# First stage of a decoder layer: another order of the work in the gaps of its recurrence

## The chip, the core and the metric

The kernel runs on one core of one Trainium2 chip. A core has five engines that run side by side, each through its own queue in order: TensorE (PE, matmuls; its weight loads show as PEld), VectorE (DVE), ScalarE (ACT), GpSimd (POOL) and SyncE (SP, here only DMAs). They wait for each other by semaphores. The metric is the device time of one execution in microseconds (us); lower is better.

## What is computed

One decoder layer on x, 16 sequences of 256 steps with 256 channels: a first stage with 16 heads of 64, a recurrence with two states S and R, then cross-attention, then a layer of experts, each followed by a layer norm. The change touches only the first stage. Its recurrence, for each head and each step:

```python
kn = k_t / max(norm(k_t), 1e-12)
r = clip(v_t - kn @ S, -1, 1)
S = a_t[:, None] * S
S = S + b_t * outer(kn, v_t - kn @ S)
R = aR_t[:, None] * R
R = R + g_t * outer(kn, r - kn @ R)
o = S.T @ q_t + R.T @ q_t
```

The decays a and aR, the gates b and g and the q, k, v are projections of the layer-normed input.

## The kernel before

The first stage (`delta_stage`, L67) works on *units*: half the heads (8) of one sequence, so 32 units. The recurrence is done in four chunks of 64 steps (c = 0 to 3); inside a chunk it is a triangular system, which is inverted ahead of time for the whole unit. One *period* (`unit_period`, written once for each engine) takes three units at a time: the recurrence of unit u0, the preparation of unit u1 (Gram products, their masks, the inversion), and the projections of unit u2. There are 31 periods; 28 of them are a loop (`Fori`) of 14 turns with two periods each, the others stand outside. Each engine has the loop in its own program and jumps back 13 times.

The recurrence of a chunk on PE is `s2_ks` (L355, from the second chunk on), `s2_u` (L365), `s2_pred` (L375), `s2_w` (L387), `s2_up` and `s2_out` (L398 to L418). In between, DVE makes the right-hand sides and the residuals (`s2_rhs`, `s2_res` with the clip at L926 to L931) and the new state (`s2_state`), and ACT copies u, w and the output out of PSUM. While one of them works, PE has a *gap*. There are 19 gaps, 4 in the first chunk (after u, pred, w, out) and 5 in each other one (after ks, u, pred, w, out). The table `FILL` (L45) says what of the preparation and of the projections goes into which gap, for PE, ACT and DVE alike; each engine does its part of an entry at its own place in the period. A number 0 to 15 is a Gram entry: 0 to 7 the products for S (bank 0 and 1 in turn, masked by DVE at L870), even numbers from 8 on the products for R (masked at L875), odd ones a turn of the keys through the identity (L315, copied out by ACT). `P0` to `P0 + 8` are the projections of u2 (decays, keys, the keys' norms, the gates). All of these share two PSUM banks, `pj[0]` and `pj[1]`; `SCAN` is a scan along time on DVE (L825), KEYS, KEYS_R and COLS multiply keys by decays on DVE, YMEAN to XVAR are the layer norms, WO the output projection.

The inversion (`s1_invert`, L879) is a substitution on DVE in blocks of 32: a setup (a transpose, a scaling and a memset), 31 steps of two instructions (L902, L905), then a transpose into x_blk (L909), a transpose into xt_all (L912) and four copies of it into the Gram tile (L916). `STEPS` (L50) says up to which step the substitution has come after which gap; what is left comes behind the last gap. The setup waits for copies of the diagonal blocks by POOL. The *join* (L330) then puts the 32-blocks together to 64-blocks with two sets of matmuls on PE (L338, L347), each evicted by ACT (L680, L687); between the two sets PE makes half of the queries of u2 (`s1_q`). u0 of the next period needs the join of this one: its first `s2_u` waits for the evictions (t2_neg) and for all four copies (xt_ready).

Of the kernel before, what the change touches and what calls it, by code (L numbers as in the profile page):

```python
# [33 lines left out]
C = 64  # L34
# [32 lines left out]
def delta_stage(nc, hold, dr, x1_dram):  # L67

    with ExitStack() as ctx:
# [5 lines left out]
        def sem(name):  # L75
# [54 lines left out]
        xt_all = kc[:, :, :, :, :].rearrange("p s j c t -> p (s j c t)")[:, 0:HALF * HALF].rearrange("p (b t) -> p b t", t=HALF)  # L130
# [15 lines left out]
            "xt_turned": 1, "xt_ready": 4, "t1_neg": 4,  # L146
# [59 lines left out]
        def _(pe):  # L206
# [42 lines left out]
            def s1_project(u, h, b, n, free):  # L249

                kind, g = n // 2, n % 2
                if kind == 0:
                    proj(u, h, bank(u, g, free[g], after("xn_ready", b, 1)), wa, g)
                elif kind == 1:
                    proj(u, h, bank(u, 2 + g, after("a_exp", u, 2 * g + 2)), wr, g)
                elif kind == 2:
                    proj(u, h, bank(u, 4 + g, free[2 + g]), wk, g)
                elif kind == 3:

                    bk = bank(u, 6 + g, after("k_copied", u, g + 1), after("ksq_ready", u, 2))  # L260
                    pe.matmul(bk[:, :], head_sum[:, :], ksq[:, g, :], start=True, stop=True).then_inc(S["s1_full"], 1)
                elif g == 0:
                    s1_gate(u, h, bank(u, 8, after("n2_clamped", u, 1)))
# [18 lines left out]
            def s1_gram(u, h, i, free):  # L282
# [6 lines left out]
                if i < 2:  # L289
                    free = free[i]  # L290
                elif i < 10:
                    free = after("g_masked", u, i - 1)
                else:
                    free = after("kcn_ready", u, 2 * c) if i % 2 else after("g_masked", u, 8 + c)
                need = {0: [after("kc_ready", u, 1), after("qrs_ready", u, 1), after("kr_ready", u, 2)],
# [34 lines left out]
            def join(u, h, free, between=lambda g: None):  # L330
# [10 lines left out]
                between(0)  # L341
                for g in range(2):
                    bk = bank(u, g, after("t1_neg", u, 2 * g + 2), after("xt_ready", u, 2))
# [6 lines left out]
                between(1)  # L350
# [1751 lines left out]
```

## Time and profile before

| | |
|---|---|
| runs | 4530.3, 4543.1, 4544.34 us |
| median | 4543.1 us |
| the profiled execution | 4544.22 us, of which the span from the first to the last instruction 4542.5 us |
| PE busy | 3966.6 us (87%) |
| DVE busy | 2703.9 us (60%) |
| ACT busy | 1735.3 us (38%) |
| POOL busy | 415.6 us (9%) |
| first stage | its 31 periods from 133 to 2824 us of the span |

The profile is of one execution. Busy is the time in which an engine has at least one instruction at work; the idle time of an engine stands with the instruction behind it, together with what ended it, and "issue" means that nothing the profile shows was waited for. Blocks of matmuls overlap a little with their neighbours, so that a block's length is somewhat more than the distance from its start to the next one's. The granted clock is a share of TensorE's full 2.4 GHz; in the records it is 1.00 or 0.50 (1.2 GHz), and a mean over a stretch lies between.

### The profile page before, as it was taken

The numbers are of one execution on the slowest core, as the hardware profiler recorded it, in microseconds if no ns is written. First come the engines' busy times: TensorE is split into PE (matmuls) and PEld (weight loads), VectorE is DVE, ScalarE is ACT, GpSimd is POOL, SyncE is SP. The second block draws the span as 40 slices with busy tenths as digits, with TensorE's granted clock in tenths as the row PEclk, the third lists the DMA queues.
The fourth block names the chain that finished last, engine by engine and source line by source line (L and its number), as shares of the span: only waits on it lengthen the run. The fifth ranks groups of instructions, "written<-read, shape, count | busy, mean of one in ns | idle before, by whom it ended". The sixth has DMA issues, their size and how long they took to land. (4 is left out here: it accounts for less than half of the span.)

```text
span 4542.5 us, 121318 instructions
## 1 busy us (share of the span) xinstructions
PE 3966.6 (87%) x50142; PEld 3044.9 (67%) x50142; DVE 2703.9 (60%) x6183; ACT 1735.3 (38%) x4067; POOL 415.6 (9%) x793
## 2 busy tenths in 40 slices
PE   5888888888888888888888887699999998989996
PEld 4677777777767777767777776566666666656653
DVE  4777767766776776777677676344444443212224
ACT  3433433443343343344334332255555554112224
POOL 0010001001001100100100110000000000400004
PEclk9999899999999989999999998899999999899998
DMA  1000000000000000000000000300000001411113
GB/s 64 5 9 2 9 9 2 9 9 3 9 2 9 9 2 9 9 2 9 9 2 9 7 2 7 136 20 18 18 18 16 18 18 65 165 53 45 47 45 103
DMA packets 71468, 113.93 MB, mean 25 GB/s; under 512 B 7552, under 2 KB 59392, under 8 KB 68992
## 3 DMA queue, kind: packets, MB, share of 16 engines
q1 hardware_dynamic: 64896, 90.39, 5.8%
q0 software_dynamic: 6144, 16.79, 1.2%
q8 instruction: 396, 6.49, 0.6%
q14 instruction: 32, 0.26, 0.0%
HBM read 67.57 MB, written 39.58 MB: 24 GB/s over the span
## 5 line engine op out<-in xcount | busy, mean ns | idle before, releaser
L1081 POOL COPY XB<-gram 32x128 f32<-32x128 f32 (+1 forms) x640 | 287.3, 449 | 2492.6 <-DVE gram L870 2337.2
L905 DVE TENSOR_TENSOR XB<-XB,tmp 128x31 f32<-128x31 f32 (+15 forms) x992 | 340.6, 343 | 34.0
L1360 ACT ACTIVATE x_sc<-x_sc,x_mx 128x256 f32<-128x256 f32 x512 | 253.7, 497 | 277.9 <-DVE x_mx L1428 277.9
L902 DVE TENSOR_TENSOR tmp<-NB,XB 128x31 f32<-128x31 f32 (+15 forms) x992 | 339.4, 342 | 30.8
L1428 DVE CUSTOM_DVE_ANT_0 x_sc<-x_ps_s,x_am 128x256 f32<-128x256 f32 x512 | 186.5, 421 | 266.5 <-PE x_ps_s L1273 266.4
L302 PE MATMUL pj<-big,kc 64*64 64x192 f32 x2048 | 209.8, 337 | 80.0 <-DVE gram L870 68.3
L407 PE MATMUL ps_out<-gram,u_sb 64*64 64x64 f32 x2048 | 253.8, 225 | 0.0
L408 PE MATMUL ps_out<-gram,w_sb 64*64 64x64 f32 x2048 | 253.6, 224 | 0.0
L405 PE MATMUL ps_out<-big,st 64*64 64x64 f32 x1536 | 231.8, 248 | 22.1 <-ACT w_sb L702 21.6
L406 PE MATMUL ps_out<-big,st 64*64 64x64 f32 x1536 | 220.6, 225 | 0.0
L302 PEld LDWEIGHTS pj<-big,kc 64*64 64x64 f32 x2048 | 147.7, 139 | 107.3 <-issue 95.6
L870 DVE TENSOR_TENSOR gram<-pj,mask 128x384 f32<-128x384 f32 x256 | 138.2, 555 | 132.3 <-PE pj L302 125.8
L1976 DVE COPY f_xtok<-f_ps_o 128x256 f32<-128x256 f32 x71 | 30.2, 425 | 313.3 <-PE f_ps_o L1728 313.3
L694 ACT ACTIVATE big<-ps_out 128x256 f32<-128x256 f32 x128 | 49.5, 387 | 412.2 <-PE ps_out L408 412.2
L407 PEld LDWEIGHTS ps_out<-gram,u_sb 64*64 64x64 f32 x2048 | 187.5, 140 | 0.0
L408 PEld LDWEIGHTS ps_out<-gram,w_sb 64*64 64x64 f32 x2048 | 187.0, 140 | 0.0
L245 PE MATMUL pj<-xn,w_a 128*128 128x256 f32 x512 | 165.7, 480 | 20.3 <-DVE xn L810 20.3
L620 ACT ACTIVATE sp<-pj,a_bias 128x256 f32<-128x256 f32 x256 | 107.5, 471 | 191.1 <-PE pj L245 191.1
L672 ACT ACTIVATE v<-ps_out 128x256 f32<-128x256 f32 x128 | 48.6, 379 | 343.2 <-PE ps_out L324 343.2
L324 PE MATMUL ps_out<-w_v,xv 128*64 128x256 f32 x1024 | 158.1, 432 | 20.5 <-ACT big L694 17.5
L875 DVE TENSOR_TENSOR gram<-pj,mask 128x512 f32<-128x512 f32 x128 | 88.5, 692 | 142.3 <-PE pj L308 142.3
L338 PE MATMUL pj<-NB,gram 32*32 32x32 f32 x4096 | 87.0, 207 | 98.0 <-DVE NB L909 98.0
(255 smaller groups left out, 9708.3 us busy)
## 6 DMA issues: line engine op xcount, KB each, us to landing
xd_scratch<-x_zeros SPq DMA_DIRECT2D x1, 9088.0 KB, 39.1
f_xtok<-xd_scratch SPq DMA_DIRECT2D x71, 128.0 KB, 2.1
yd_scratch<-f_xtok SPq DMA_DIRECT2D x71, 128.0 KB, 1.7
xin<-in_xT SPq DMA_DIRECT2D x16, 256.0 KB, 4.4
y<-in_xT SPq DMA_DIRECT2D x16, 256.0 KB, 3.0
x_scratch<-x SPq DMA_DIRECT2D x16, 256.0 KB, 3.0
x_x<-x_scratch SPq DMA_DIRECT2D x16, 256.0 KB, 3.1
x_cx<-in_ctxT SPq DMA_DIRECT2D x16, 256.0 KB, 3.1
```

Of the source, the lines that this page charges most:

```text
L245: mm = pe.matmul(to[:, jj * T:(jj + 1) * T], w[:, k, J * P:(J + 1) * P], xn[:, k, :], start=k == 0, stop=k == KT - 1)
L302: mm = pe.matmul(bk[r:r + C, jj * W3:(jj + 1) * W3].rearrange("p (m t) -> p m t", m=3), kc[r:r + C, 0, j, c, 1:SEG], big[h][r:r + C, KR_S: ...
L324: mm = pe.matmul(ps_out[par * C:(par + 1) * C, 1, :, :].rearrange("p j t -> p (j t)"), xv[:, k, c * C:(c + 1) * C], wv[:, k, (h * 2 + par) ...
L405: pe.matmul(o, st[r:r + C, old, 0, j, :], big[h][r:r + C, QR_S, j, c, 1:SEG], start=True, stop=False)
L406: pe.matmul(o, st[r:r + C, old, 1, j, :], big[h][r:r + C, QR_R, j, c, 1:SEG], start=False, stop=False)
L407: pe.matmul(o, u_sb[r:r + C, j, :], G[h][r:r + C, 0, c, j, 2 * C:W3], start=c == 0, stop=False)
L408: mm = pe.matmul(o, w_sb[r:r + C, j, :], G[h][r:r + C, 1, c, j, C:2 * C], start=False, stop=True)
L902: dve.tensor_tensor(t, NB[:, s + 1:HALF, s:s + 1].to_broadcast([P, n, m]), XB[:, s:s + 1, 0:m].to_broadcast([P, n, m]), ALU.mult).then_inc ...
L905: dve.tensor_tensor(XB[:, s + 1:HALF, 0:m], XB[:, s + 1:HALF, 0:m], t, ALU.subtract).then_inc(inv, 1)
L1081: pool.tensor_copy(dv[rows, s, cs, :, :], G[h][rows, s, cs, :, half * HALF:half * HALF + HALF]).then_inc(S["diag"], 1)
L1360: act.activation(sc[:, h % SB, qt, :], sc[:, h % SB, qt, :], ACT.Exp, scale=-1.0, bias=mx[:, h % SB, qt:qt + 1], accum_out=sums[:, h % SB, ...
L1428: dve.tensor_tensor_reduce(sc[:, slot, qt, :], ps_s[par][:, qt, :], am[i][:, qt, :], -1.0, 3.0e38, ALU.add, ALU.min, mx[:, slot, qt:qt + 1 ...
```

## The change

All of it is order and waits; each engine's operations stay the same in number and shape, but for two copies that go to another engine.

- `FILL` is written anew. The Gram products begin in the first gap (0 and 1 with P0 and P0 + 1) and are through in gap 10; P0 + 2 and P0 + 3 move to gap 5, the two scans to gaps 5 and 6, the projections of the keys to gaps 10 and 11, their norms to 12 and 14, the gates to gap 15. Gaps 8, 9, 13 and 16 to 18 have nothing for PE (before: 11, 14 and 18).
- Each Gram product and each projection now waits for the one that had its bank before (`taken`, `emptied`), in whatever order they come; before, the waits were written for one order.
- `STEPS`: the setup and two steps of the substitution come in gap 9 (third chunk), 5 steps are done after gap 10, 9 after 12, 15 after 13, 18 after 15, and 13 stay behind the last gap. Before, the setup came in gap 11 and 25 steps were done by gap 18.
- The tail of a period: PE makes the first queries, the first set of the join, the other queries, the second set. ACT copies the even rows of xt_all (0-31 and 64-95) into the Gram tile, between the two sets of evictions; DVE copies only the odd ones. xt_all now lies in the second half of kc alone. u0's first matmul waits for ACT's evictions, which stand behind these copies.
- The work on u2 that ACT and DVE did in the tail moves: the exponentials of the decays to gaps 15 and 17, the normed keys (NORM) to DVE's gap 14, one inverse to gap 15, the gates' last step to gap 18. The queries' scaling (QUERIES_S, QUERIES_R) moves from DVE's tail into gap 0 of the next period. KEYS is divided: its first product, KEYS_P, moves into the tail, the second, KEYS_S, stays in gap 0. COLS for S moves from gap 2 to gap 0, its part for R (COLS_R) stays in gap 2; KEYS_R moves from gap 1 to 3. The four copies of the queries now come in another order, three of them behind the join's evictions.

The core of the diff:

```diff
-SCAN, KEYS, KEYS_R, COLS, YMEAN, YVAR, XMEAN, XVAR, WO, P0 = range(200, 210)
-FILL = [(P0, KEYS), (P0 + 1, YMEAN, KEYS_R), (P0 + 2, COLS), (P0 + 3, YVAR),
-        (XMEAN, 0, 1), (2, 3, SCAN), (4, 5, 6), (7, 8, SCAN), (9, 10, XVAR),
-        (11, 12), (13, 14, 15), (), (WO,), (P0 + 4,),
-        (), (P0 + 5,), (P0 + 6, P0 + 7), (P0 + 8,), ()]
-
-STEPS = {11: 0, 12: 4, 13: 8, 14: 12, 15: 15, 16: 18, 17: 21, 18: 25}
+SCAN, NORM, COLS, QUERIES_R, KEYS_R, COLS_R, YMEAN, YVAR, XMEAN, XVAR, WO = range(200, 211)
+EXPS_S, EXPS_R, KC_S, GATED, LN, QUERIES_S, KEYS_P, KEYS_S, TAKE_Y, V3, WO3, Q0, Q1, JOIN_A, JOIN_B = range(240, 255)
+EVICT_A, EVICT_B, TURNED_EVEN, Q_S0, Q_S1, Q_R0, Q_R1 = range(260, 267)
+P0 = 220
+
+FILL = [(COLS, QUERIES_S, KEYS_S, P0, P0 + 1, 0, QUERIES_R, YMEAN, 1),
+        (2, 3),
+        (YVAR, 4, 5, XMEAN, COLS_R),
+        (KEYS_R, 6, 7),
+        (8,),
+        (9, 10, 11, P0 + 2, P0 + 3, SCAN, 12),
+        (XVAR, SCAN),
+        (13, 14),
+        (),
+        (),
+        (15, P0 + 4),
+        (P0 + 5,),
+        (P0 + 6,),
+        (),
+        (P0 + 7, WO, NORM),
+        (EXPS_S, P0 + 8, KC_S),
+        (),
+        (EXPS_R,),
+        (GATED,)]
+STEPS = [0, 0, 0, 0, 0, 0, 0, 0, 0, 2, 5, 5, 9, 15, 15, 18, 18, 18, 18]
+PE_TAIL = (V3, WO3, Q0, JOIN_A, Q1, JOIN_B)
+ACT_TAIL = (Q_S0, V3, EVICT_A, TURNED_EVEN, EVICT_B, Q_S1, Q_R0, Q_R1)
...
                 gaps = iter(FILL)
-                free = [after("t2_neg", u0, 2), after("t2_neg", u0, 4), after("g_masked", u1, 3 * NC),
-                        after("kcn_ready", u1, 2 * NC)]
-                if u2 is not None:
-                    gram_free = [after("a_exp", u2, 6), after("a_exp", u2, 8)]
-                    join_free = [after("bg_exp", u2, 8), after("n2_clamped", u2, 2)]
-                else:
-                    gram_free, join_free = free[0:2], free[2:4]
+                last_in = [after("t2_neg", u0, 2), after("t2_neg", u0, 4)]
+
+                def emptied(i):
+
+                    if i < 8:
+                        return after("g_masked", u1, i + 1)
+                    if i < 4 * NC:
+                        c = (i - 8) // 2
+                        return after("kcn_ready", u1, 2 * c + 2) if i % 2 else after("g_masked", u1, 9 + c)
+                    n = i - P0
+                    return (after("a_exp", u2, 2), after("a_exp", u2, 4), after("a_exp", u2, 6), after("a_exp", u2, 8),
+                            after("k_copied", u2, 1), after("k_copied", u2, 2), after("n2_clamped", u2, 1),
+                            after("n2_clamped", u2, 2), after("bg_exp", u2, 8))[n]
+
+                def taken(i):
+                    free = last_in[i % 2]
+                    last_in[i % 2] = emptied(i)
+                    return free
...
-                s1_v(u1, h1, NC - 1, after("o_copied", u0, NC))
-                s2_wo(u0, h0, NC - 1)
-                if u2 is not None:
-                    s1_q(u2, h2, 0)
-                join(u1, h1, join_free, lambda g: s1_q(u2, h2, 1) if g == 0 and u2 is not None else None)
+                for i in PE_TAIL:
+                    if i == V3:
+                        s1_v(u1, h1, NC - 1, after("o_copied", u0, NC))
+                    elif i == WO3:
+                        s2_wo(u0, h0, NC - 1)
+                    elif i in (Q0, Q1) and u2 is not None:
+                        s1_q(u2, h2, i - Q0)
+                    elif i == JOIN_A:
+                        join_a(u1, h1, last_in)
+                    elif i == JOIN_B:
+                        join_b(u1, h1)
...
+            def evict_a(u, h):
                 for g in range(2):
                     act.wait_ge(*after("join_full", u, 1 + g))
                     act.wait_ge(*after("xt_turned", u, 1))
@@ -680,7 +725,16 @@
                         act.activation(t1s[r + HALF:r + C, 16 * g:16 * g + 16, :],
                                        pj[g][r + HALF:r + C, :].rearrange("p (b t) -> p b t", t=HALF), ACT.Copy,
                                        scale=-1.0).then_inc(S["t1_neg"], 1)
-                between()
+
+            def turned_even(u, h):
+                gm = G[h][:, :, :, :, :].rearrange("p s c j w -> p (s c j) w")
+                act.wait_ge(*after("xt_turned", u, 1))
+                for q in (0, 2):
+                    act.activation(gm[HALF * q:HALF * q + HALF, :, 0:HALF], xt_all[HALF * q:HALF * q + HALF, :, :],
+                                   ACT.Copy).then_inc(S["xt_even"], 1)
+
+            def evict_b(u, h):
+                gm = G[h][:, :, :, :, :].rearrange("p s c j w -> p (s c j) w")
                 for g in range(2):
                     act.wait_ge(*after("join_full", u, 3 + g))
                     for r in (0, C):
...
-                s1_v(u1, h1, NC - 1)
-                if u2 is not None:
-                    for s in range(2):
-                        s1_exps(u2, h2, s)
-                    s1_q(u2, h2, 0)
-                    s1_gated(u2, h2)
-                join(u1, h1, lambda: s1_q(u2, h2, 1) if u2 is not None else None)
+                for i in ACT_TAIL:
+                    if i == V3:
+                        s1_v(u1, h1, NC - 1)
+                    elif i == EVICT_A:
+                        evict_a(u1, h1)
+                    elif i == TURNED_EVEN:
+                        turned_even(u1, h1)
+                    elif i == EVICT_B:
+                        evict_b(u1, h1)
+                    elif i in (Q_S0, Q_S1) and u2 is not None:
+                        s1_q(u2, h2, QR_S, (i - Q_S0,))
+                    elif i in (Q_R0, Q_R1) and u2 is not None:
+                        s1_q(u2, h2, QR_R, (i - Q_R0,))
...
-                    for q in (1, 3, 0, 2):
-                        half = q % 2
-                        dve.tensor_copy(gm[32 * q:32 * q + 32, :, half * HALF:(half + 1) * HALF],
-                                        xt_all[32 * q:32 * q + 32, :, :]).then_inc(S["xt_ready"], 1)
+                    for q in (1, 3):
+                        dve.tensor_copy(gm[HALF * q:HALF * q + HALF, :, HALF:C], xt_all[HALF * q:HALF * q + HALF, :, :]
+                                        ).then_inc(S["xt_odd"], 1)
...
                             ln2_scale(last_b)
                         elif i == XMEAN and next_b is not None and h0 == 1:
                             ln1_centre(next_b)
-                    if at[0] in STEPS:
+                    if STEPS[at[0]] > at[1]:
+                        if at[1] == 0:
+                            s1_invert(u1, h1, 0, 0)
...
                     fill()
                 s1_invert(u1, h1, at[1], HALF - 1)
-                take_y(u0, h0, b0)
-                if u2 is not None:
-                    s1_kn(u2, h2)
-                    s1_queries(u2, h2)
-                if next_b is not None and h0 == 1:
-                    ln1_scale(next_b, u2)
+                for i in DVE_TAIL:
+                    if i == TAKE_Y:
+                        take_y(u0, h0, b0)
+                    elif i == LN and next_b is not None and h0 == 1:
+                        ln1_scale(next_b, u2)
+                    elif u2 is not None:
```

## Rows read from the trace of the kernel before

**Rows 1.** Stretches of the first stage: length, busy (count) PE PEld DVE ACT POOL, clock, DMA.
```profile
214.88:2663.36 2448.48, 2112.23 (x37521) 1764.49 (x37521) 1790.74 (x3388) 953.90 (x2059) 254.89 (x560) 0.93 0.02 7
999.07:1036.60 37.53, 34.02 (x518) 28.20 (x516) 23.36 (x34) 13.19 (x26) 5.72 (x9) 0.89 0.08 23
1164.30:1174.60 10.30, 8.62 (x188) 7.40 (x190) 7.91 (x9) 3.44 (x6) 0.00 (x0) 0.50 0.01 3
1236.00:1263.30 27.30, 19.84 (x454) 15.83 (x452) 25.80 (x52) 18.89 (x39) 0.00 (x0) 1.00 0.01 2
1263.30:1266.70 3.40, 3.31 (x21) 2.81 (x22) 1.10 (x1) 0.71 (x2) 0.00 (x0) 0.50 0.02 5
```

**Rows 2.** Timeline of PE: start, length, line, tiles, shape, count, idle before and releaser.
```profile
1024.67 1.54 PE L302 MATMUL pj<-big,kc 64*64 64x192 f32 x8 [2.27 <-DVE gram L870]
...
1033.49 1.15 PE L315 MATMUL pj<-ident,kc 128*64 128x64 f32 x32
...
1165.98 3.63 PE L338 MATMUL pj<-NB,gram 32*32 32x32 f32 x128 [3.80 <-DVE NB L909]
...
1176.50 0.68 PE L372 MATMUL ps_uw<-v,gram 64*64 64x64 f32 x16 [0.51 <-ACT gram L687]
...
1253.34 2.21 PE L338 MATMUL pj<-NB,gram 32*32 32x32 f32 x128 [2.16 <-DVE NB L909]
1255.49 1.99 PE L245 MATMUL ps_up<-xn,w_q 128*128 128x256 f32 x8
1257.41 2.21 PE L347 MATMUL pj<-gram,XB 32*32 32x32 f32 x128
1263.39 1.12 PE L372 MATMUL ps_uw<-v,gram 64*64 64x64 f32 x16 [3.76 <-issue]
```

**Rows 3.** Timeline of DVE: setup, state, last residual and first step, transposes and copies.
```profile
1044.64 1.94 DVE L887 STREAM_TRANSPOSE NB<-XB 128x1024 f32<-128x1024 f32 x1
...
1049.17 0.20 DVE L902 TENSOR_TENSOR tmp<-NB,XB 128x31 f32<-128x31 f32 x1
...
1051.24 0.68 DVE L941 TENSOR_TENSOR st<-st,ps_up 128x512 f32<-128x512 f32 x1
1051.95 0.76 DVE L946 TENSOR_TENSOR st<-st,l_end 128x256 f32<-128x256 f32 x2
...
1062.57 0.42 DVE L931 TENSOR_TENSOR rhs_s<-rhs_s,ps_ks 128x256 f32<-128x256 f32 x1
...
1075.04 2.03 DVE L909 STREAM_TRANSPOSE NB<-XB 128x1024 f32<-128x1024 f32 x1
1076.89 1.94 DVE L912 STREAM_TRANSPOSE kc<-XB 128x1024 f32<-128x1024 f32 x1
1078.86 2.83 DVE L916 COPY gram<-kc 32x1024 f32<-32x1024 f32 x4
```

**Rows 4.** DVE by line, steps 0-14, 15-17, 18-30, all periods: busy, mean ns, idle.
```profile
L905 DVE TENSOR_TENSOR XB<-XB,tmp 128x31 f32<-128x31 f32 (+14 forms) x15 | 5.1, 342 | 0.5
...
L905 DVE TENSOR_TENSOR XB<-XB,tmp 128x256 f32<-128x256 f32 (+2 forms) x3 | 1.3, 424 | 0.1
...
L905 DVE TENSOR_TENSOR XB<-XB,tmp 128x247 f32<-128x247 f32 (+12 forms) x13 | 4.2, 327 | 0.4
...
L835 DVE TENSOR_TENSOR kn<-kn,ksq 128x1024 f32<-128x1024 f32 x30 | 36.6, 1218 | 0.0
```

**Rows 5.** ACT by line over 30 periods: count, busy us, mean ns, idle before, releasers.
```profile
L620 ACT ACTIVATE sp<-pj,a_bias 128x256 f32<-128x256 f32 x240 | 100.8, 471 | 179.9 <-PE pj L245 179.9
...
L680 ACT ACTIVATE XB<-pj 32x512 f32<-32x512 f32 x120 | 70.7, 589 | 109.5 <-DVE kc L912 79.0 <-PE pj L338 28.4
...
L655 ACT ACTIVATE kc<-sp 128x1024 f32<-128x1024 f32 x60 | 60.1, 1049 | 0.7
...
L587 ACT ACTIVATE ksq<-pj,n_less 128x512 f32<-128x512 f32 x60 | 41.2, 687 | 38.0 <-PE pj L261 38.0
...
L592 ACT ACTIVATE ksq<-ksq,rkn_bias 128x1024 f32<-128x1024 f32 x30 | 34.5, 1149 | 1.0
```

More of the change, by code:

```diff
@@ L328, in s1_v, with join_a @@
                 mm.then_inc(S["v_full"], 1)
-            def join(u, h, free, between=lambda g: None):
+            def join_a(u, h, free):
                 gm = G[h][:, :, :, :, :].rearrange("p s c j w -> p (s c j) w")
@@ L455, in fill @@
                         if i < 4 * NC:
-                            s1_gram(u1, h1, i, gram_free)
-                        elif i >= P0 and u2 is not None:
-                            s1_project(u2, h2, b2, i - P0, free)
+                            s1_gram(u1, h1, i, taken(i))
+                        elif P0 <= i < P0 + 9:
+                            if u2 is not None:
+                                s1_project(u2, h2, b2, i - P0, taken(i))
                         elif i == YMEAN and last_b is not None:
@@ L758, in _ @@
                 s1_exps(0, 0, s)
-            for g in range(2):
-                s1_q(0, 0, g)
+            for slot in (QR_S, QR_R):
+                s1_q(0, 0, slot)
             for s in range(2):
@@ L774, in _ @@
             ln1_rs(1)
-            s1_q(1, 1, 0)
-            join(0, 0, lambda: s1_q(1, 1, 1))
+            for slot in (QR_S, QR_R):
+                s1_q(1, 1, slot)
+            s1_inverse(1, 1, 0)
+            evict_a(0, 0)
+            turned_even(0, 0)
+            evict_b(0, 0)
             unit_period(0, 0, 0, 1, 1, 2, 0, 1, None)
@@ L858, in s1_keys_r, with s1_cols, s1_scaled @@
                 dve.tensor_tensor(a, a, flat(kn[:, :, :, 1:SEG]), ALU.mult).then_inc(S["krr_ready"], 1)
-            def s1_cols(u, h):
-                for s in range(2):
-                    dve.wait_ge(*after("kc_exp", u, s + 1))
-                    a = flat(kc[:, s, :, :, 1:SEG])
-                    dve.tensor_tensor(a, a, flat(kn[:, :, :, 1:SEG]), ALU.mult).then_inc(S[("kc_ready", "kc2_ready")[s]], 1)
+            def s1_cols(u, h, s):
+                dve.wait_ge(*after("kc_exp", u, s + 1))
+                a = flat(kc[:, s, :, :, 1:SEG])
+                dve.tensor_tensor(a, a, flat(kn[:, :, :, 1:SEG]), ALU.mult).then_inc(S[("kc_ready", "kc2_ready")[s]], 1)
+            def s1_scaled(u, h, i):
+                if i == KEYS_P:
+                    s1_keys_p(u, h)
+                elif i == COLS:
+                    s1_cols(u, h, 0)
+                elif i == QUERIES_S:
+                    s1_queries(u, h, QR_S)
+                elif i == KEYS_S:
+                    s1_keys(u, h)
             def s1_mask(u, h, i):
@@ L960, in fill @@
                             at[2] += 1
-                        elif i == KEYS:
-                            s1_keys(u1, h1)
+                        elif i == NORM and u2 is not None:
+                            s1_kn(u2, h2)
+                        elif i == QUERIES_R:
+                            s1_queries(u1, h1, QR_R)
                         elif i == KEYS_R:
                             s1_keys_r(u1, h1)
-                        elif i == COLS:
-                            s1_cols(u1, h1)
+                        elif i == COLS_R:
+                            s1_cols(u1, h1, 1)
                         elif masked(i):
                             s1_mask(u1, h1, i)
+                        elif i in (KEYS_P, COLS, QUERIES_S, KEYS_S):
+                            s1_scaled(u1, h1, i)
                         elif i == YMEAN and last_b is not None:
@@ L1042, in _ @@
             s1_invert(0, 0, 16, HALF - 1)
-            s1_queries(1, 1)
+            for i in DVE_TAIL:
+                s1_scaled(1, 1, i)
             ln1_scale(1, 1)
```

114 lines of the change are left out of this document (66 added, 48 removed).

## The prediction

> **What bounds the kernel now.** I read the busy times by stretch first. The 31 periods of the first stage run from 133 to 2824 us of the span, and the 28 of the loop lie between 214.88 and 2663.36: 87.45 us each on the mean, with TensorE (PE) busy for 2112.23 of 2448.48 us at a mean granted clock of 0.93 [rows 1]. So PE is the engine to look at, but it idles 12 us in a period and loses some more at half clock (1.2 instead of 2.4 GHz). Next comes PE's timeline, to see where it idles. In the middle of a period it waits 2.27 us for a mask that stands behind a scan in VectorE's (DVE) queue; ahead of the join it waits 2.16 to 3.80 us for DVE's substitution; and behind the join up to 3.76 us, put down to "issue" [rows 2]. Then DVE's timeline: setup and 31 steps of the substitution, two transposes and four copies form a chain that ends in the join [rows 3, 4]. Last ScalarE (ACT), whose queue empties the banks in between [rows 5].
>
> I divide a period into three legs: (a) from u(0), the first matmul of the recurrence, to the end of the last residual, res(3); (b) from there to the join's first matmul; (c) from that to the next u(0). Leg b today: res(3) ends at 1062.57 + 0.42 and the transpose for the join ends at 1075.04 + 2.03 [rows 3], 14.1 us later, for 16 steps and the transpose. Leg c today is 1263.39 - 1253.34 = 10.05 us at full clock with the loop's jump back in it, and 1176.50 - 1165.98 = 10.5 us without the jump, but at half clock [rows 2], as the stretch 1164.3 to 1174.6 shows (0.50) [rows 1].
>
> **Leg a, new.** *Up to the end of ks(2).* Today this is 37.53 us, of which PE is busy 34.02 at a clock of 0.89 [rows 1]. A clock of 0.89 is 8.3 us at half speed; some 7.2 of them busy give 3.6 us of loss, so the work is 30.4 us. The new gaps bring four more blocks ahead of ks(2), the turns 11 and 13 and the Grams 12 and 14: a turn is 1.15 us [rows 2], the others I take as alike and subtract the overlap, 4.1 us in all: 34.5 us. The waits in the new order, by following both queues: Gram 0 takes the bank that P0 leaves, and ACT comes to P0's exponentials only behind half an eviction of the join (1.2), three copies of queries (1.8), the inverse (1.0) and u's eviction (0.4), plus 0.9 of its own [rows 5]: 5.2 us after u(0), while PE, behind u(0) and two projections of 1.99 [rows 2], stands ready at 4.4: 0.8. Gram 3 waits 0.2 for the mask behind QUERIES_R; Gram 8 waits 0.7 for mask 6, behind KEYS_R; w(1) and two smaller waits 0.6. Sum 2.3, so ks(2) ends at 36.8. The 2.27 us wait of today goes, since the scans now stand where PE has four projections and Grams to do.
>
> *From there DVE is the bound*, as the substitution now begins at once. rhs(2) 0.4; setup 4.5 (1044.64 to 1049.17); steps 0 to 14 at twice 5.1 plus 0.9 between them, 11.1; res(2) 1.2; state(2) 0.7 + 0.8; rhs(3) 0.4 [rows 3, 4]: 19.1, so rhs(3) ends at 55.9. PE meanwhile has 15 us of its own and ends P0+7 at about 53.1; the clamp, logarithm and exponential behind it take 0.7 + 1.15 + 1.15 [rows 5], to 56.1. NORM waits for that, 0.2 after DVE is free: the two chains meet almost exactly. NORM 1.2, three steps 2.7, res(3) 1.2 [rows 3, 4]: leg a is 61.2 us. What is queued behind the waiting NORM is the three steps and res(3), and for res(3) PE waits about 1.3 us ahead of w(3). In a period that starts behind the jump, u(0) and P0 run at half clock, as today (1263.3 to 1266.7 at 0.50 [rows 1]), but ACT has then caught up, so Gram 0 is late by 1.0 only; the mean of the next batch's x lengthens gap 6: 62.3 us.
>
> **Leg b, new.** 13 steps stay instead of 16: twice 4.2 plus 0.8 and some start-up, 9.4 us [rows 4], then the transpose 2.0 [rows 3] and 0.15: 11.55 us, so 2.6 less than today. PE has then done V3, WO and Q0 and still idles 2 us.
>
> **Leg c, new.** Without the jump ACT sets the end: the second transpose 1.9 [rows 3], four evictions of the join 2.4, the even rows, two copies of 32x1024, and two more evictions 1.2 before u(0) may start. No row shows ACT copying 32x1024; its nearest rows are 128x1024 in 1.05 us and 32x512 in 0.59 [rows 5], so 1.05 each. Below it could be 0.7, what DVE takes (four in 2.83 [rows 3]); above 1.2, two of 32x512. Sum 7.5 us from the join's start. With the jump PE itself sets the end: the join's and Q1's blocks last 2.21 + 1.99 + 2.21 [rows 2], 6.3 with overlap, and the stop behind them 3.76 - that doesn't depend on ACT, whose evictions are done 2.2 us earlier: 10.0 us, as today. So moving the even rows pays nothing at the 13 jumps. The Trainium skill (Runtime: NRT & Kernel Launch, section Instruction fetch mechanics) says that a taken branch breaks the sequential prefetch and stalls until the target's page is fetched; the trace agrees, with 3.76 us of "issue" at the jump and 0.51 where there is none.
> The Trainium skill (ScalarE: Activation LUTs, section Rules for kernel authors) advises VectorE for simple elementwise work, which speaks against ACT copying the even rows. The rows agree on the rate (0.7 against 1.05); by that rule leg c without the jump would be some 1.4 us shorter with those copies left on DVE, beside ACT's evictions, and the sum would be 20 us lower than the one below.
>
> **The sum.** Period before a jump: 61.2 + 11.55 + 10.0 = 82.75. Period behind one: 62.3 + 11.55 + 7.5 = 81.35. Mean 82.05. Added, since the trace of before can't place them: half clock around the join, 0.65 in leg c; half clock at the start of a period that no jump precedes, 0.7 in leg a of every second one, 0.35 on the mean; and 0.8 for waits too short to be followed. The ends of the clock's part are 0 and what the slow join of today costs, blocks of 3.63 + 3.78 + 2.73 in place of 6.3 [rows 2], 3.6. So 83.85 us, and 87.45 - 83.85 = 3.6 us for each of 28 periods, 101 us. The three outer periods gain leg b alone, 7 us together. From the profiled execution's 4544.2 us (1.1 above the median of 4543.1) that leads to **4436 us**. The prologue's moves (an inverse and the keys' product, one place earlier or later) are costed at nothing: they lie beside PE's projections of the second unit, and without that cover would cost 1.0 and 1.2 us once. No DMA is moved. ks(1) now waits for all four copies of queries, done some 12 us before it. POOL's copies of the diagonals, for which the setup waits, follow mask 14, which is done 3.5 us ahead of the setup.
>
> **Rivals.**
> *The clock falls at every join.* PE idles 2 us ahead of it, and 3.80 us of idling today is followed by a join at half clock; against it, 2.16 us isn't [rows 2]: 1236.0 to 1263.3 ran at 1.00 [rows 1]. Price: 3.6 in leg c in place of 0.65, less 0.5 that ACT's evictions take anyway, 2.45 us a period on the forecast: 4436 + 28 x 2.45 = 4505 us.
> *The clock holds and the hand-off is smooth:* neither surcharge is due; 82.05 us a period, 28 x 5.4 + 7 = 158 us less: 4386 us.
> *The masks come late, and it is slower.* In the first chunk the Grams wait for masks, and the masks now queue behind six multiplies of 1.2 us each (COLS, QUERIES_S, KEYS_S, QUERIES_R, COLS_R, KEYS_R) [rows 4] in DVE's queue, with only two banks to run ahead in. Today one such wait costs 2.27 us [rows 2]. I found slacks of 0 to 0.9 us at masks 1, 4, 5 and 6. If three such multiplies come through in full, 3 x 1.2, the gain is gone; from 3.6 us a period on the kernel is slower, and with a scan (2.3) behind them in every second period it is 4.75 us: 28 x 1.15 less the outer periods' 7 gives 4570 us. For it speaks how little slack there is; against it that PE has two projections, two Grams and a mean in the gap where four of the six stand.
> *Nothing is freed:* leg a grows by what leg b gives, because NORM pulls ACT's 3 us chain between two residuals: 4535 to 4544 us.
>
> **How the numbers follow.** Chances: forecast, 4400 to 4475, 0.50; clock falls 0.20; clock holds 0.15; masks late 0.10; nothing freed 0.05. A measurement of this kernel tells 0.3%, 14 us, from no change, so faster means under 4530. Faster: 0.50 + 0.15 + most of 0.20, 0.83; same 0.06; slower 0.11. The range leaves out the two last cases and the far ends: 4385 to 4520.
>
> **What would show it.** Right: leg b at 11.5 us and leg a within 2 us of 62; no wait of Grams over 1 us on L870's masks; NORM's multiply starting within half a microsecond of the exponential's end; the join still started by DVE's transpose; 10 us of leg c at each jump and under 9 elsewhere. Wrong: a join at 0.50 in most periods (first rival); PE waits for masks adding up to over 3 us before ks(2) (third); a join that waits for PE and not for DVE would mean that the chain of substitution steps was not the bound.

## The result: 4386.7 us, and where the time went

The changed kernel takes 4386.66 us (median of 4 runs, 4378.02 to 4395.33) against 4536.7 us before (4529.27 to 4544.34): ratio 0.9661, 95% interval [0.9644, 0.9677]. The profiled execution took 4387.77 us, span 4386.0. That is 156.5 us less than the profiled execution before, where I had forecast 108; 4387 lies under the 4400 to 4475 to which I gave a chance of 0.50, and just inside the wide range (4385 to 4520).

I cut both traces into the three legs of the prediction, over the 28 periods of the loop. In the loop an even period ends in the jump back, an odd one begins behind it (13 jumps).

| mean of 28 periods, us | before | forecast | after |
|---|---|---|---|
| leg a, u(0) to the end of res(3) | 63.20 | 62.9 (61.75 + 0.35 + 0.8) | 60.95 |
| leg b, to the join's first matmul (x_ready + 0.15) | 14.22 | 11.55 | 11.49 |
| leg c, from there to the next u(0) | 10.03 | 9.4 (8.75 + 0.65) | 9.60 |
| period | 87.45 | 83.85 | 82.03 |

28 x 5.41 = 151.5 us; the three outer periods gave 6.7, the prologue 2.8, the later stages took 4.5 back.

Of the page of the changed kernel, its busy times. PE is busy for 85 us less than before with as many matmuls (the mean clock of the span is 0.952 in place of 0.935); ACT's 65 us more are the even rows, 62 copies of 1.05 us.

```profile
PE 3881.3 (88%) x50142; PEld 2998.7 (68%) x50142; DVE 2634.3 (60%) x6119; ACT 1800.3 (41%) x4131; POOL 416.7 (9%) x793
```

The busy times by stretch, columns as in [rows 1]: the loop; leg a up to ks(2) of an even period (12) and of the odd one behind it (13); the join of 12 with the jump; the start behind the jump; the join of 13; and in period 5 the time between res(3) and the join.

```profile
209.60:2506.55 2296.95, 2029.19 (x37520) 1716.67 (x37521) 1730.15 (x3332) 1010.79 (x2115) 255.43 (x560) 0.96 0.02 7
1112.25:1148.40 36.15, 34.93 (x608) 29.96 (x608) 23.34 (x33) 15.02 (x32) 9.12 (x20) 1.00 0.08 24
1195.94:1232.51 36.57, 36.21 (x608) 31.27 (x608) 20.54 (x30) 12.51 (x28) 9.12 (x20) 0.95 0.01 2
1184.40:1195.94 11.54, 7.72 (x264) 6.77 (x262) 7.41 (x8) 9.12 (x14) 0.00 (x0) 0.85 0.02 4
1195.94:1199.50 3.56, 3.56 (x22) 2.99 (x23) 0.87 (x1) 1.23 (x3) 0.00 (x0) 0.53 0.02 5
1268.20:1276.01 7.81, 6.28 (x264) 5.70 (x265) 6.59 (x9) 5.76 (x9) 0.00 (x0) 1.00 0.02 4
598.80:609.00 10.20, 9.32 (x85) 8.14 (x86) 9.38 (x25) 1.79 (x5) 0.00 (x0) 0.50 0.01 2
```

PE is idle for 1.2 us ahead of ks(2) in the even period, and 0.4 in the odd one, although that one begins at 0.53. Next the timeline of PE in these two periods, the rows that answer to [rows 2]:

```profile
1117.11 0.87 PE L319 MATMUL pj<-big,kc 64*64 64x192 f32 x8 [0.40 <-ACT sp L665]
...
1129.49 1.09 PE L325 MATMUL pj<-big,kc 64*64 64x128 f32 x16 [0.45 <-DVE gram L954]
...
1141.28 0.68 PE L414 MATMUL ps_uw<-rhs_s,gram 64*64 64x64 f32 x16 [0.37 <-DVE rhs_s L1014]
...
1184.27 2.54 PE L355 MATMUL pj<-NB,gram 32*32 32x32 f32 x128 [2.11 <-DVE NB L993]
1186.74 3.24 PE L269 MATMUL ps_up<-xn,w_q 128*128 128x256 f32 x8
1189.91 2.21 PE L367 MATMUL pj<-gram,XB 32*32 32x32 f32 x128
1195.94 0.62 PE L391 MATMUL ps_uw<-v,gram 64*64 64x64 f32 x9 [3.82 <-issue]
...
1233.12 0.68 PE L391 MATMUL ps_uw<-rhs_s,gram 64*64 64x64 f32 x16 [0.61 <-DVE rhs_s L1004]
...
1257.03 0.68 PE L414 MATMUL ps_uw<-rhs_s,gram 64*64 64x64 f32 x16 [1.62 <-DVE rhs_s L1014]
```

The wait of 2.27 us for a mask is gone; Gram 0, Gram 8 and w(1) wait 0.40, 0.45 and 0.37. The join still waits for DVE's transpose, 2.1 us in these two periods. In four of the 28 (1, 5, 19 and 21) it doesn't: there the clock falls around res(3) and stays at half up to about x_ready, as the last row above shows for period 5 (0.50), so that PE gets through its own work late, and the join starts 1.8 to 1.9 us later than x_ready would let it:

```profile
611.19 2.21 PE L355 MATMUL pj<-NB,gram 32*32 32x32 f32 x128
```

The transpose ended at 609.13 here, and leg c is 9.0 to 9.1 us in these four. The join of period 12 loses its clock on the way (Q1 takes 3.24 us instead of 1.99), and the stop at the jump is there as before. From ks(2) on PE waits for DVE, as DVE's timeline of period 13 shows ([rows 3] before):

```profile
1232.89 1.96 DVE L971 STREAM_TRANSPOSE NB<-XB 128x1024 f32<-128x1024 f32 x1
...
1250.99 0.41 DVE L1004 TENSOR_TENSOR rhs_s<-v,ps_ks 128x256 f32<-128x256 f32 x1
1251.93 1.22 DVE L907 TENSOR_TENSOR kn<-kn,ksq 128x1024 f32<-128x1024 f32 x1 [0.52 <-ACT ksq L637]
...
1256.47 0.42 DVE L1014 TENSOR_TENSOR rhs_s<-rhs_s,ps_ks 128x256 f32<-128x256 f32 x1
...
1266.18 2.02 DVE L993 STREAM_TRANSPOSE NB<-XB 128x1024 f32<-128x1024 f32 x1
1268.03 1.94 DVE L996 STREAM_TRANSPOSE kc<-XB 128x1024 f32<-128x1024 f32 x1
```

From the setup's first transpose (1232.89) to the join's (1266.18 + 2.02) DVE stands still for only 0.5 us, ahead of NORM, and 0.2 in the setup, apart from some hundredths between one instruction and the next. And ACT in the same join: evictions, even rows, evictions, then u(0) at 1276.01:

```profile
1270.06 2.43 ACT L725 ACTIVATE XB<-pj 32x512 f32<-32x512 f32 x4 [2.88 <-DVE kc L996]
1272.51 2.13 ACT L733 ACTIVATE gram<-kc 32x1024 f32<-32x1024 f32 x2
1274.67 2.42 ACT L741 ACTIVATE gram<-pj 32x512 f32<-32x512 f32 x4
```

### The profile page after: what moved, and what is told of

It is laid out like the page before. It is cut to its first block and busy times, and to the rows that moved or that the text cites. A ratio compares the mean times of both kernels' runs of the same rounds, so it can differ in the third digit from the quotient of the medians.

```text
span 4386.0 us, 121395 instructions
## 1 busy us (share of the span) xinstructions
PE 3881.3 (88%) x50142; PEld 2998.7 (68%) x50142; DVE 2634.3 (60%) x6119; ACT 1800.3 (41%) x4131; POOL 416.7 (9%) x793
## 5 line engine op out<-in xcount | busy, mean ns | idle before, releaser
L341 PE MATMUL ps_out<-w_v,xv 128*64 128x256 f32 x1024 | 146.7, 407 | 20.5 <-ACT big L748 17.5
L424 PEld LDWEIGHTS ps_out<-big,st 64*64 64x64 f32 x1536 | 150.9, 137 | 20.2 <-issue 20.2
L414 PEld LDWEIGHTS ps_uw<-rhs_s,gram 64*64 64x64 f32 x2048 | 75.9, 137 | 121.6 <-issue 119.8
L1460 ACT ACTIVATE x_pt<-x_ps_t 128x512 f32<-128x512 f32 x256 | 136.5, 583 | 53.2 <-PE x_ps_t L1377 51.5
```

The lines of the kernel that those rows point to most:

```text
L341: mm = pe.matmul(ps_out[par * C:(par + 1) * C, 1, :, :].rearrange("p j t -> p (j t)"), xv[:, k, c * C:(c + 1) * C], wv[:, k, (h * 2 + par) ...
L424: pe.matmul(o, st[r:r + C, old, 0, j, :], big[h][r:r + C, QR_S, j, c, 1:SEG], start=True, stop=False)
L1460: act.activation(pt[:, h % 4, :, :], ps_t[h % 2][:, :, :], ACT.Copy).then_inc(S["pt_copied"], 1)
```

## The experiments

Theory: past ks(2) DVE's chain (setup, 31 steps, three residuals, NORM, transpose) sets legs a and b, and the gain is that this chain begins two chunks earlier; leg c is set by the jump, by ACT's copies of even rows and by the clock. Rivals stand with each run. Legs are means over the 28 periods, "even" and "odd" where the two kinds differ; differences are to the changed kernel's 4386.7 us. The kernel before, timed again beside each group of runs, had medians of 4536.7 to 4544.8 us, so a difference of less than some 10 us between runs of different groups says little.

**e1: three steps behind res(3).**

```diff
-STEPS = [0, 0, 0, 0, 0, 0, 0, 0, 0, 2, 5, 5, 9, 15, 15, 18, 18, 18, 18]
+STEPS = [0, 0, 0, 0, 0, 0, 0, 0, 0, 2, 5, 5, 9, 15, 15, 15, 18, 18, 18]
```

> Three substitution steps go from the gap before res(3) to the gap behind it; their total stays. In the changed kernel VectorE runs without a pause from rhs(2) to res(3), so three steps of 0.91 us fewer ahead of res(3) bring it 2.75 us earlier, and three more behind it put x_ready 2.75 us later after res(3). Theory (from masks to join it is one VectorE chain, and only its length counts): leg a 2.7 shorter, leg b 2.7 longer, the period within 0.3 us of 82.0, the kernel within 10 us of the changed one, about 4387. Rival (each step left behind the last residual costs by itself, because ahead of it there is slack): leg a stays at 60.9, leg b is 14.2, the period is 84.7, the kernel 2.7 x 31 = 84 us slower, about 4470.

4489.6 us, ratio to before 0.9893 [0.987, 0.9916]: 103 us slower. Leg a fell by 1.3 only (59.65), leg b grew by 2.7, leg c by 1.9 (11.50). 31 x 3.3 = 102. So the theory missed, for two reasons, one in DVE's timeline and one in PE's of period 13:

```profile
1299.12 0.42 DVE L1009 TENSOR_TENSOR rhs_s<-v,ps_pred 128x256 f32<-128x256 f32 x1 [1.28 <-PE ps_pred L402]
```
```profile
1314.48 3.62 PE L355 MATMUL pj<-NB,gram 32*32 32x32 f32 x128 [4.78 <-DVE NB L993]
1318.04 3.78 PE L269 MATMUL ps_up<-xn,w_q 128*128 128x256 f32 x8
1321.75 2.63 PE L367 MATMUL pj<-gram,XB 32*32 32x32 f32 x128
```

Ahead of res(3) DVE now waits 1.28 us for PE: rhs(3), u(3) and pred(3) are a second chain close below, so only 1.4 us of the three steps can be saved there. And PE idles 4.8 us ahead of the join instead of 2.1; its first half then runs at half clock in all 28 periods. The rival's size (84) is nearer, its reason (slack ahead of res(3)) half right.

**e2: the old amounts of steps.**

```diff
+STEPS = [0, 0, 0, 0, 0, 0, 0, 0, 0, 0, 0, 1, 4, 8, 12, 15, 18, 21, 25]
```

> The substitution gets the old kernel's amounts again (setup in gap 11, then to 4, 8, 12, 15, 18, 21, 25 in the gaps behind it); the fill of the gaps and the tails stay new. Theory (starting three chunks in is half of the gain): VectorE idles about 5 us between rhs(2) and res(2) where nine steps lay, seven more steps fall between there and res(3) and three more behind it; leg a is 3.7 us longer, leg b 2.75, a period about 6 us longer, the kernel 170 to 200 us slower than the changed one, 4560 to 4585, slower than the kernel before as well. Rival (the masks done early are all that counts, the steps find room anywhere): leg b alone 2.75 longer, about 85 us, 4470. Second rival (steps cost the same wherever they are): within 10 us of 4387.

4584.8 us, ratio 1.0105 [1.0082, 1.0127]: 198 us slower, as the theory has it. Leg a 64.89 (+3.9), leg b 14.24 (+2.8), leg c 9.48. So the refilled gaps without the early steps are slower than the kernel before.

**e6: the old gaps and steps, with the new tails and waits.**

```diff
+FILL = [(COLS, QUERIES_S, KEYS_S, P0, QUERIES_R), (P0 + 1, YMEAN, KEYS_R), (P0 + 2, COLS_R), (P0 + 3, YVAR),
+        (XMEAN, 0, 1), (2, 3, SCAN), (4, 5, 6), (7, 8, SCAN), (9, 10, XVAR),
+        (11, 12), (13, 14, 15), (), (WO,), (P0 + 4,),
+        (), (P0 + 5,), (P0 + 6, P0 + 7), (P0 + 8,), (EXPS_S, EXPS_R, KC_S, GATED, NORM)]
+STEPS = [0, 0, 0, 0, 0, 0, 0, 0, 0, 0, 0, 1, 4, 8, 12, 15, 18, 21, 25]
```

> The gaps' contents and the substitution's amounts are the old kernel's again (in the spirit of the old order: Gram products from the fifth gap on, substitution from gap 11), while the new tails stay: even rows copied by ScalarE, each Gram product waiting for the one that emptied its bank, the queries' copies in the new order. Theory (the refilled gaps and the early substitution carry the gain, the tail next to nothing): leg a back to 63, leg b to 14, within 25 us of the kernel before, 4515 to 4560. Rival (the tail and the finer waits carry a good part): leg c at 9.6 instead of 10.2 and small waits gone throughout, clearly under 4500.

4594.1 us, ratio 1.0109 [1.0089, 1.013], slower than either expected. Leg a 63.09, as before; leg b 15.21, a microsecond over the old 14.22, because NORM now stands in the last gap ahead of the substitution's rest (1.2 us); leg c 10.73. So the tails and finer waits give nothing by themselves in this arrangement, and NORM's place is a price that the early steps must first pay.

**e4: NORM in DVE's tail.**

```diff
-        (P0 + 7, WO, NORM),
+        (P0 + 7, WO),
...
-DVE_TAIL = (LN, TAKE_Y, KEYS_P)
+DVE_TAIL = (LN, TAKE_Y, NORM, KEYS_P)
```

> The scaling of the next unit's keys (1.2 us on VectorE, plus 0.5 us of waiting for ScalarE's ksq ahead of it) goes from gap 14, where it lies ahead of res(3), to VectorE's tail, between taking the unit's output and the keys' product. Theory (VectorE's chain from rhs(2) to res(3) sets leg a, and the tail has room): leg a 1.7 us shorter, b and c the same, 1.7 x 31 = 53 us faster than the changed kernel, about 4335. Rival (TensorE or ScalarE is the bound there and VectorE's chain has slack): leg a the same, within 10 us. Second rival (the tail has no room: keys' product and the first Gram product come later by 1.2 us): leg a the same or up to 1.2 longer, 0 to 37 us slower, up to 4424.

4391.6 us (4373.0 to 4406.7), ratio 0.9665 [0.9625, 0.9705]: no gain. Leg a fell by 0.5, leg c grew by 1.2 (10.84). PE's timeline in period 13:

```profile
1276.07 2.69 PE L355 MATMUL pj<-NB,gram 32*32 32x32 f32 x128 [2.08 <-DVE NB L993]
1278.69 3.78 PE L269 MATMUL ps_up<-xn,w_q 128*128 128x256 f32 x8
1282.40 3.63 PE L367 MATMUL pj<-gram,XB 32*32 32x32 f32 x128
1285.95 1.12 PE L391 MATMUL ps_uw<-v,gram 64*64 64x64 f32 x16
1287.00 3.35 PE L269 MATMUL pj<-xn,w_a 128*128 128x256 f32 x7
```

The same pause of 2.08 us as in the changed kernel, where the join of period 13 ran at 1.00; here the clock falls in it and stays at half into the next period, in 17 periods in a row. By the time alone both rivals fit; by leg a none of the three does. Where the clock holds the chain did get shorter (leg a is 59.27 us in period 2), and the clock took it back. Runs e9 and e10 below, where the clock mostly holds, show how much of it is real.

**e11: 0.9 us more for DVE in gap 5.**

```diff
+                    if at[0] == 5:
+                        if not isinstance(u1, int) or u1 > 0:
+                            dve.wait_ge(*after("t2_neg", u1, 0))
+                        dve.memset(NB[:, :, :], 0.0)
```

> The changed kernel with one operation more on VectorE: a fill of 0.9 us of a buffer that is overwritten later, in gap 5, behind the masks of four Gram products and ahead of rhs(2). It asks whether VectorE's masks and scalings have slack in the first three chunks, which the prediction left open with 0.9 us of waits of Gram products for masks. Theory (they have: VectorE waits 1.8 us for TensorE ahead of rhs(2)): the period the same, within 8 us of the changed kernel, 4379 to 4395. Rival (TensorE's Gram products follow the masks closely, so that the masks set ks(2)): leg a 0.9 longer, 0.9 x 31 = 28 us slower, about 4415.

4395.3 us, ratio 0.9676 [0.9656, 0.9697] beside 0.9661 [0.9644, 0.9677]: 8.7 us more, not told apart from none by the times alone. The traces do: PE's waits ahead of ks(2) in odd periods are unchanged (0.22 + 0.14), in even ones that of w(1) rises from 0.37 to 1.02 us (the whole leg: 60.53 to 61.18 where the clock holds):

```profile
1147.98 0.68 PE L414 MATMUL ps_uw<-rhs_s,gram 64*64 64x64 f32 x16 [1.02 <-DVE rhs_s L1014]
```

So DVE had 0.26 us of slack there in even periods and all of 0.9 in odd ones. Between the theory and the rival; in even periods the masks were closer to the edge than the gain of 156 us lets one think. As the fill stands behind the last masks of gap 5, it tells this place, not every mask before it.

**e5: PE's loop written out.**

```diff
-            with pe.Fori(0, B - 2) as b:
+            for b in range(B - 2):
```

> TensorE's loop over pairs of units is written out (14 copies of its body in the program); ScalarE, VectorE and the others keep theirs. Of TensorE's own jumps nothing is left. Theory (the 3.5 us in which TensorE issues nothing between the join's end and u(0) in 13 periods are its own jump, and the half clock behind is what follows from it): leg c of these periods falls from 11.2 to about 8.3, 2.9 x 13 = 38 us faster than the changed kernel, about 4349. Rival (the stop is the jump of ScalarE or VectorE, which TensorE waits for): leg c stays at 11.2, within 10 us. Second rival (code that runs on is fetched no faster than a jump): stalls of the same kind elsewhere in the period, 0 or slower.

4349.6 us, ratio 0.9569 [0.9553, 0.9585]: 37 us faster. Leg c of the 13 periods that ended in a jump fell by 3.2 us (11.43 to 8.24 from x_ready), 41 us together; the others stayed at 8.3. The stop was PE's own jump. No stall of that length came elsewhere: two periods have new pauses put down to "issue", the longest 0.76 us. The Trainium skill (Runtime: NRT & Kernel Launch, section Instruction fetch mechanics) says that a taken branch whose target is not among the pages held stalls until it is fetched; the 3.5 to 4.0 us of "issue" at the jump, and their absence here, agree.

**e3: even rows copied by DVE.**

```diff
-ACT_TAIL = (Q_S0, V3, EVICT_A, TURNED_EVEN, EVICT_B, Q_S1, Q_R0, Q_R1)
+ACT_TAIL = (Q_S0, V3, EVICT_A, EVICT_B, Q_S1, Q_R0, Q_R1)
...
+                    for q in (0, 2):
+                        dve.tensor_copy(gm[HALF * q:HALF * q + HALF, :, 0:HALF], xt_all[HALF * q:HALF * q + HALF, :, :]
+                                        ).then_inc(S["xt_even"], 1)
```

> The two copies of the even rows go back from ScalarE to VectorE, behind the copies of the odd rows. On ScalarE they took 1.06 us each between the two evictions of the join, and the trace has ScalarE as the last before u(0) in the periods that do not end in the loop's jump (8.3 us from x_ready to u(0)). Theory (ScalarE's copies sit on the end of leg c): without a jump leg c becomes 1.2 to 1.4 us shorter, with a jump it does not change since the jump's stop ends later: 15 to 17 periods x 1.3 = about 20 us faster than the changed kernel, 4367. Rival (the copies on ScalarE are what the change gained in leg c): leg c 0.5 us or more longer without a jump, the kernel 8 us or more slower, 4395 and above.

4365.6 us, ratio 0.9614 [0.9594, 0.9635]: 21 us faster, the size that was expected. Where the clock holds and no jump follows, leg c ends 6.91 us behind x_ready instead of 7.81 (period 13 of each), 0.9 and not 1.3. The size is luck in part: 15 x 0.9 is 13.5 us, and six joins of odd periods start 1.8 to 2.0 us late here, as in period 5 above, against four. The rest came in the even periods, to which the theory gave nothing: in the changed kernel the clock falls in the join of 11 of the 14, so that Q1 takes 3.2 to 3.7 us, in this run in one (1.99 elsewhere). Why it falls there less often is not shown. The Trainium skill (ScalarE: Activation LUTs, section Rules for kernel authors) advises VectorE for simple elementwise work; carried over to these copies that holds here, and the change would have been better without this part.

**e7 and e12: matmuls that keep PE at work ahead of the join**, eight, added to the changed kernel (e7) and to the one with three steps behind (e12):

```diff
...
+                        for k in range(8):
+                            pe.matmul(ps_pred[:, 1, :, :].rearrange("p j t -> p (j t)"), wq[:, 0, 0:P], xn[:, 0, :],
+                                      start=True, stop=True)
```

> TensorE gets eight matmuls of 256 columns into an unused half of a PSUM bank ahead of the join (added work that computes nothing that is used), in the 2.1 us in which it waits for the inverted blocks. Theory (this idle time is why the clock drops to half in the join of the periods that end in the jump): the join's second half is at the full clock, leg c of these periods about 1 to 1.6 us shorter, 13 to 20 us faster than the changed kernel, about 4370. Rival (the stop of the jump alone lowers the clock, and the added matmuls only stand in the way): within 10 us or slower by up to 0.9 us a period, 4387 to 4415.

4457.3 us, ratio 0.9801 [0.9781, 0.9821]: 71 us slower, which neither side expected. PE's timeline of period 13, and its stretch behind res(3):

```profile
1307.28 3.62 PE L532 MATMUL ps_pred<-xn,w_q 128*128 128x256 f32 x16
1310.83 2.21 PE L356 MATMUL pj<-NB,gram 32*32 32x32 f32 x128
1312.97 1.99 PE L270 MATMUL ps_up<-xn,w_q 128*128 128x256 f32 x8
1314.90 2.21 PE L368 MATMUL pj<-gram,XB 32*32 32x32 f32 x128
```
```profile
1291.10:1304.60 13.50, 11.91 (x118) 9.25 (x115) 12.44 (x34) 4.47 (x15) 0.00 (x0) 0.50 0.01 2
```

The eight take 3.62 us (16 instructions in the trace) where the changed kernel has a gap of 2.1; that is my sizing, and by itself it starts the join 1.4 us behind x_ready, as in 11 of the 28 periods. In the other 17 the clock falls already ahead of the eight. In period 13 PE runs at half clock from 1291.1 to 1304.6, comes to the eight at 1307.28, 1.9 us behind x_ready (1305.35), and the join starts 5.5 us behind it; over these 17 it is 2.7 to 5.6, over all 28 2.9 on the mean. With the clock held, then, the eight would delay the join by 1.2 us a period; the rest of the 2.7 that it is on the mean comes from the clock, which leaves them no pause to stand in. In the changed kernel the clock makes PE late for the join in 4 periods; why in 17 here stays open. All 28 joins ran at full clock, both halves; that part of the theory held.

> The kernel with three substitution steps behind res(3), plus eight matmuls that compute nothing used, ahead of the join: there TensorE stands idle for 4.8 us, so that their 3.6 us fit in, and the join is at half clock in every period (its first half takes 3.62 us instead of 2.21). Theory (the idle time lowers the clock, and that is most of the 103 us by which this kernel is slower than the changed one): the join's first half is at the full clock again, leg c falls from 11.6 to about 9.3, 2.2 x 31 = 68 us faster than with the three steps behind alone, about 4420. Rival (the clock has another cause, or the loss lies in legs a and b): within 15 us of 4490.

4460.4 us, ratio 0.9825 [0.9807, 0.9843]: 29 us faster than without the eight, not 68. Here they fit, and the join's first half took 2.21 to 2.3 us in 23 of 28 periods instead of 3.62 in all. Leg c of the odd periods fell by 2.0, close to the 2.2 expected, of the even ones by 0.8 only, since the stop at the jump grew from 3.7 to 4.7 us on the mean (it is 4.7 in e7, too), and leg a grew by 0.6. Why the stop grows with matmuls that stand well ahead of it stays open.

**e8 to e10: the edits together.** e8 has the edits of e3, e4, e5 and e7:

> Four edits at once on the changed kernel: even rows copied by VectorE, scaling of the next unit's keys in VectorE's tail, TensorE's loop written out, and eight matmuls ahead of the join that compute nothing used. Theory (they act on different legs and add up): 20 + 53 + 38 + 10 = about 120 us faster than the changed kernel, 4260 to 4290. Rival (they uncover one common bound, TensorE's own work of some 73 us a period): less than half of the sum, 4330 or more.

4302.3 us, ratio 0.9466 [0.945, 0.9483]: 84 us faster, between the theory's 120 and the rival's 60. Leg a 59.57, leg c 8.02, clock 1.00. The eight matmuls push the join to 1.4 us behind x_ready; hence four in e9 (`range(4)`):

> The combined kernel with four matmuls ahead of the join in place of eight (they still compute nothing that is used). In the combined kernel the eight took 3.62 us at the full clock and ended 1.4 us after x_ready; four take 1.81 us and end ahead of it. Theory (four are enough to keep the clock, and the join then starts at x_ready + 0.15): leg c 8.2 - 1.25 = 6.9 us, 1.25 x 31 = 39 us faster than the combined kernel, about 4263. Rival (four leave too long a pause, and the clock falls in the join as in the kernel with the scaling in the tail alone): leg c 8 to 10, 4300 or more.

4275.7 us, ratio 0.941 [0.9391, 0.943]: 27 us less again (not 39), 111 us under the changed kernel. The join starts 0.16 us behind x_ready, leg c is 6.83 us and the clock 0.99; leg a is 0.3 longer, as Gram 0 waits 1.7 us instead of 1.3 in most even periods. It is the fastest version of this study, 5.9% under the kernel before. The unused matmuls are probably part of what pays: the next run, which has them but not NORM's move, lies 37 us under the 4328.5 to which the edits e3 and e5 add up (4386.7 - 21.1 - 37.1). That the two add up is not shown, as no run has them without the matmuls. e10 is e9 with NORM in gap 14 again:

> As the kernel before it in this group (even rows by VectorE, TensorE's loop written out, four unused matmuls ahead of the join), but the scaling of the next unit's keys stays in gap 14, ahead of res(3). Theory (moving it is worth the 1.3 us by which it shortened leg a in the combined kernel, and only the fallen clock hid that when it was moved alone): leg a 60.9 against 59.6, about 40 us slower than the kernel before it in this group, about 4303. Rival (the tail pays it back also where the clock holds): within 10 us of it.

4291.5 us, ratio 0.9449 [0.9432, 0.9467]: 16 us slower than with NORM in the tail, not 40. Where the clock holds, leg a of odd periods is 60.18 against 58.93, the 1.25 that was expected; of even ones 60.32 against 60.44. The wait of Gram 0 in an even period says why, first with NORM in the tail, then without:

```profile
1234.74 0.87 PE L320 MATMUL pj<-big,kc 64*64 64x192 f32 x8 [1.69 <-DVE big L923]
```
```profile
1081.11 0.87 PE L320 MATMUL pj<-big,kc 64*64 64x192 f32 x8 [0.32 <-ACT sp L670]
```

In the tail ahead of an even period DVE also scales the next batch's x (1.4 us), so NORM there delays KEYS_P and what follows it, and Gram 0 with them; in front of an odd one it is free. Leg a is only half of the difference between the two traces. The other half is leg c (6.83 against 7.30): in e10 the clock falls between rhs(3) and the join in 23 of 28 periods and six joins start 0.9 to 3.6 us late, in e9 it falls there in six and no join is over 0.3 us late; why is not shown. Alone (e4), where DVE's tail lacks the 1.4 us of e3's copies, even periods gain too where the clock holds in leg a (59.27, 59.55 and 59.59 us in periods 2, 22 and 24, against 60.53), and the clock hid it all.

## Why the prediction was wrong in size, and what of it held

- **Leg b: right.** 11.49 us against 11.55, thirteen steps and the transpose.
- **DVE as the bound past ks(2): right.** From the end of ks(2) to that of rhs(3) 18.9 us against 19.1; NORM begins at 55.57 us (even periods) against 56.1 and within 0.04 us of the exponential's end; the two chains do meet there, with a wait of 0.5 instead of 0.2. The run with the old amounts of steps shows that there is no gain without the early ones: +198 us.
- **Leg a's waits and surcharges: the step that failed.** "Sum 2.3, so ks(2) ends at 36.8", "62.3 us" behind a jump, and "0.8 for waits too short to be followed" made 62.9 us; measured 60.95. In even periods Gram 0 waits 0.3 to 0.5 (not 0.8), Gram 3 not at all, Gram 8 0.45, w(1) 0.37: 36.15 us at full clock, -0.65. Behind a jump the leg takes 61.03 and not 62.3: PE's first matmuls run slow there, and in that time ACT and DVE catch up, so the half clock takes the place of Gram 0's wait instead of adding to it. Period 1 begins at full clock, waits 1.05 us for Gram 0 and ends leg a at 60.44; period 13 begins at half clock, waits nothing there and ends it at 60.95: 0.5 us, where I had added 1.1. (Their Grams 0 begin 5.38 and 5.88 us into the period, and from ks(2) to rhs(3) even and odd periods alike take 18.9 us, so nothing that stands in gap 6 lengthens leg a.) The 0.8 were not there at all. Of the 0.35 for slow starts half came (4 of 14 even periods at 61.7 instead of 60.5, and without Gram 0's wait). On the mean: -0.33 - 0.64 - 0.8 - 0.18 = -1.95 us, times 28 = 55 us.
- **Leg c: right in sum.** 9.60 against 9.4. The parts: 11.28 us ahead of a jump against 10.0, since in 10 of 13 the clock falls in the first set of the join or in Q1 (9.9 to 10.0 in the other three); 8.14 elsewhere against 7.5, with 7.7 where the join starts on time and runs at full clock, and 9.0 to 9.1 in the four periods where the clock falls around res(3) and the join waits for PE. "The join still started by DVE's transpose" thus missed in four of 28, where PE at half clock is later than DVE. Even rows on ACT 1.05 us each, as forecast.
- **The rivals.** The time is that of "the clock holds and the hand-off is smooth", 4386, but by luck and not by its steps: leg c paid the clock's surcharge in full, and leg a was shorter than without any. "The clock falls at every join" did not come, though one edit on DVE's chain brought it in most periods (e4). "The masks come late" did not come either: no Gram waited over 0.5 us for one; the slack was as thin as I had feared in even periods, 0.26 us at one place.
- The prologue gave 2.8 us where I had set nothing, the outer periods 6.7 against 7, the later stages took 4.5 that no part of the change explains; I leave that open.

## What to carry to other kernels

When two queues are followed, don't add a slow start to the waits behind it: an engine that is late finds its inputs ready, and here only the larger of the two counted. A chain that is the bound (here DVE's substitution) is worth starting earlier even if other work must be moved at a loss, but measure both together: the refilled gaps without the early steps were slower than the kernel before (e2), and so were the new tails and waits with the old gaps and steps (e6). And if the engine with the clock gets something to do ahead of a hand-off, size it from the trace: with the other edits, four unused matmuls of 0.45 us were 27 us faster than eight, which start the join late in every period. Then look at the clock in the whole period, and not only at the hand-off: it can fall in another place instead.

## What the runs showed of the hardware that I had not expected

- The pause of PE ahead of the join does not by itself tell its clock. With 4.8 us of pause all 28 joins began at 1.2 GHz; with the same 2.08 us the join of period 13 ran at 2.4 GHz in the changed kernel and fell to 1.2 in the kernel with NORM in the tail, and there the half clock went on through 17 periods; with the pause filled by eight matmuls all 28 ran at 2.4, but in 17 of these periods the clock was at 1.2 ahead of the eight instead, from around res(3) on. What decides between the two at the same pause stays open.
- The stop at PE's jump is 3.5 to 4.0 us in the changed kernel (mean of 13: 3.8), and 4.0 to 5.1 (mean 4.7) in both kernels with 16 more matmul instructions at the end of a period.
- ACT copies 32x1024 within SBUF in 1.05 us and DVE in 0.69. ACT's exponential over 128x1024 (L701) takes 1.05 as well, so in these two groups the length of a row tells the time, and not how many partitions take part.
